# Cross-attention's first keys and queries made in the stage in front, and expert tables made in the stage that routes, in a joined decoder kernel

**Profiler page.** How to read it: one execution, slowest core, us unless ns; L and a number is a source line. 1 busy time by engine, 2 the same in 40 slices (tenths; PEclk the granted TensorE clock), 3 DMA queues, 4 the chain that set the end, 5 groups by cost and what they waited for, 6 DMA issues and landing times. The chain is left out here.

```text
span 1630.7 us, 37495 instructions
## 1 busy us (share of the span) xinstructions
PE 1310.9 (80%) x11474; PEld 1105.6 (68%) x11475; DVE 973.1 (60%) x3142; ACT 607.7 (37%) x1397; POOL 806.2 (49%) x845
## 2 busy tenths in 40 slices
PE   7999848999989259999999589499989993299930
PEld 6888737888878147877888478388879883156620
DVE  2777735777766524433334388477879883255536
ACT  1544513544545112222222199145444451133310
POOL 1222256677763263676550354566777742112246
PEclk7999959999998579999999799599999995589975
DMA  3000037766763260222200131476666641912223
GB/s 122 20 22 18 12 99 189 187 172 180 183 187 92 89 249 28 103 103 105 100 26 23 58 104 57 123 200 189 189 176 182 167 104 50 366 56 76 77 82 105
DMA packets 123779, 190.41 MB, mean 117 GB/s; under 512 B 36738, under 2 KB 108282, under 8 KB 121082
## 3 DMA queue, kind: packets, MB, share of 16 engines
q1 hardware_dynamic: 102046, 103.82, 22.1%
q10 hardware_dynamic: 12016, 48.18, 10.7%
q0 software_dynamic: 9584, 36.74, 6.5%
HBM read 133.99 MB, written 57.80 MB: 118 GB/s over the span
## 5 line engine op out<-in xcount | busy, mean ns | idle before, releaser
L1032 ACT ACTIVATE xa_pT<-xa_ps_t 121x400 f32<-121x400 f32 (+1 forms) x384 | 180.5, 504 | 194.8 <-PE xa_ps_t L875 190.3
L875 PE MATMUL xa_ps_t<-xa_qs,xa_ks 112*121 112x200 f32 (+1 forms) x768 | 157.2, 311 | 11.9 <-POOL xa_qs L777 9.8
L856 PE MATMUL xa_ps_s<-xa_ks,xa_qs 96*100 96x362 f32 x512 | 136.3, 348 | 24.1 <-DMA xa_qs<-qd 11.8
L777 POOL TENSOR_TENSOR xa_qs<-xa_nzT,xa_w_pick 16x800 fp32r<-16x800 f32 x64 | 98.5, 1539 | 101.7 <-ACT xa_nzT L1020 66.0
L875 PEld LDWEIGHTS xa_ps_t<-xa_qs,xa_ks 112*121 112x121 f32 (+1 forms) x768 | 129.1, 190 | 24.0 <-issue 8.4
L1090 DVE TENSOR_REDUCE xa_nmx<-xa_ps_s 100x2 f32<-100x722 f32 x128 | 115.0, 905 | 42.8 <-PE xa_ps_s L856 41.7
L1098 DVE CUSTOM_DVE_ANT_0 xa_junk<-xa_ps_s,xa_mb 100x361 bf16<-100x361 f32 x256 | 125.4, 529 | 11.8 <-issue 11.6
L1673 DVE TENSOR_TENSOR ff_h<-ff_ps_u,ff_rg 128x512 f32<-128x512 f32 x64 | 44.3, 692 | 121.0 <-PE ff_ps_u L1591 78.0
L1621 PE MATMUL ff_ps_y<-w_split,ff_hT_hi 128*128 x256 | 98.5, 418 | 7.1 <-DVE ff_hT_lo L1677 5.5
L836 POOL DMA_INDIRECT xs<-xa_xo,r_slot x64 | 65.8, 1028 | 72.4 <-DVE r_slot L1191 62.7
L2074 POOL TENSOR_TENSOR ff_rstd<-ff_ve,ff_minus_half 128x1 f32<-128x1 f32 x40 | 30.3, 758 | 135.2 <-DVE ff_ve L2180 135.2
(11 more groups left out here) (316 smaller groups left out, 3814.1 us busy)
## 6 DMA issues: line engine op xcount, KB each, us to landing
xa_ks<-kd ACTq DMA_DIRECT2D x192, 181.0 KB, 3.9
kd<-xa_kp SPq DMA_DIRECT2D x64, 362.0 KB, 3.5
w_raw<-in_ff_w POOLq DMA_DIRECT2D x4, 3072.0 KB, 10.3
xa_ctx<-in_ctxT SPq DMA_DIRECT2D x32, 361.0 KB, 4.5
xa_qs<-qd SPq DMA_DIRECT2D x192, 50.0 KB, 2.2
w_first<-in_ff_w POOLq DMA_DIRECT2D x3, 3072.0 KB, 10.4
ff_x<-xs SPq DMA_DIRECT2D x72, 128.0 KB, 2.0
ys<-ff_y SPq DMA_DIRECT2D x72, 128.0 KB, 1.7
```

The source lines that it names most:

```text
L777: pool.tensor_tensor(qs[k][rows, h, :, :, :].rearrange("p r g n -> p (r g) n"), nzT[h][rows, :].unsqueeze(1).to_broadcast([ONES, 8, ROWS]) ...
L856: done = pe.matmul(ps_s[0:ROWS, 2 * (p % 2) + r, 0:KEYS_EVEN], qs[at.slot(1)][0:PACK, p // 4, r, p % 4, :], ks[k][0:PACK, p, :], start=Tru ...
L875: done = pe.matmul(ps_t[0:kn, u % 2, g * 2 * ROWS:(g + 1) * 2 * ROWS], ks[k][0:PACK + ONES, 2 * t + g, k0:k0 + kn], qs[at.slot(0)][0:PACK ...
L1032: act.activation(pT[at.slot(0, 2)][0:kn, 4 * t:4 * t + 4, c, :], ps_t[0:kn, u % 2, 0:QUAD].rearrange("p (h n) -> p h n", h=4), ACT.Exp).th ...
```

**Timings so far.**

| | us |
|---|---|
| runs | 1624.7, 1634.78, 1640.8 (median 1634.78) |
| the profiled execution, time | 1632.41 |
| its span | 1630.7 |
| mean granted clock of TensorE | 0.897 |
| stage starts | first cross-attention 218.30, ff0 556.92, second cross-attention 1030.14, ff1 1381.49 |

**Computes.**

```python
x = _layernorm(x + _L0_attn_ref(x, ...))              # causal self-attention, rotary positions
x = _layernorm(x + _L0_xattn_ref(x, ctx, ctx, ...))   # q = x@wq.T+bq, k = ctx@wk.T+bk, v = ctx@wv.T+bv, softmax(q k / 4) v
x = _layernorm(x + _L0_ffn_ref(x, ...))               # 8 experts, top 2, relu(g)*u, inner size 1024
x = _layernorm(x + _L1_attn_ref(x, ...))              # state = decay_t*state + update_t, out = gate*state
x = _layernorm(x + _L1_xattn_ref(x, ctx, ctx, mask, ...))
x = _layernorm(x + _L1_ffn_ref(x, ...))               # 16 experts, top 2, layer norm and gelu inside, inner size 256
```

**Modification.**

1. A class `Lead` holds the tensors, semaphores and helper functions of the keys and queries. `self_attention` and `recurrence` get it and call the helpers in their own last iterations, with a PSUM bank that is free there (`lead.use`). So the first two sequences' keys and the first sequence's queries go through projection, split, store and packed load in the stage in front, and `cross_attention` starts its loops at `begin=-1`. The memsets go to POOL in iterations 1 to 3 of self-attention and 1 to 9 of the recurrence; the split of the weights goes from DVE to POOL.
2. The tables are cut in two. `TileTables` is now part of a cross-attention: count, tails and tile list are made there, and the fills are shared by SP, ACT and POOL in the proportion 3, 2, 3. `ChoiceTables` stays with the experts.
3. Semaphores of `Early` and its kin are cleared together with their stage's, and `early.end()`, `weights.end()` and `first.end()` with their barriers are gone.
4. Loads of the next stage's first two row blocks (`fetch_x`) are issued in iteration 3 or 2 instead of behind the loop. In ff1, `body` issues a tile's load ahead of `release(g)`.

```diff
-    def end(self):
-        self.nc.clear_and_free_semaphores(self.sems)
+    def end(self, *over):
+
+        self.nc.clear_and_free_semaphores(self.sems + [sem for one in over for sem in one.sems()])
         self.nc.all_engine_barrier()
...
@@ self_attention, SP
+                if isinstance(i, int) and i == 15:
+                    lead.store_k(sp, 0, lead.at(-3))
+                    lead.store_k(sp, 1, lead.at(-3))
+                if isinstance(i, int) and i == 16:
+                    lead.store_q(sp, lead.at(-2))
+                    lead.load_k(sp, 0, lead.at(-2))
+                    lead.load_k(sp, 1, lead.at(-2))
+                if isinstance(i, int) and i == 17:
+                    lead.store_k(sp, 0, lead.at(-2))
+                    lead.load_q(sp, lead.at(-2))
                 if at.on(-2):
                     need(sp, s["xo"], i - 1)
                     sp.dma_start(x_out[i - 2], xo[at.slot(-2, 2)][:, :]).then_inc(stored[at.slot(-2, 2)], 16)
...
@@ self_attention, PE
                     done.then_inc(s["prj1"], 1)
+                if isinstance(i, int) and i == 15:
+                    lead.project_keys(pe, 0, lead.at(-2))
                 if at.on(0):
                     bank_transposes(2, i)
+                if isinstance(i, int) and i == 15:
+                    lead.project_keys(pe, 1, lead.at(-2))
+                if at.on(0):
                     bank_transposes(3, i)
...
+                if isinstance(i, int) and i == 14:
+                    pe.wait_ge(s["q_sb"], SEQS)
+                    pe.wait_ge(s["k_sb"], SEQS)
+                    lead.project_keys(pe, 0, lead.at(-3))
+                    lead.project_keys(pe, 1, lead.at(-3))
...
@@ Lead
+    def project_keys(self, pe, m, at):
...
+        for c in range(KC):
+            for nw, nx in self.PARTS:
+                done = pe.matmul(self.bank[:, 0:KEYS_EVEN], self.wkr[nw][:, c, m * P:(m + 1) * P], self.cr[nx][at.slot(3)][:, c, :],
+                                 start=c == 0 and nw == nx, stop=c == KC - 1 and nw == 1)
+        done.then_inc(self.k_ps[m], 1)
...
@@ cross_attention
-            pipeline(pool, SEQS, 4, 3, SEQS - 4, body, ring=4)
-            for k in ring:
-                pool.wait_ge(sent[k], 32 * (SEQS // 4))
+            pipeline(pool, SEQS, 4, 3, SEQS - 4, body, ring=4, begin=-1)
+            tables.fill_tails(pool, xs, 2)
...
@@ recurrence
+                if isinstance(i, int) and i == 2:
+                    for k in both:
+                        sp.wait_ge(stored[k], 16)
+                    lead.early.fetch_x(sp, x_out)
+                    for n in (-3, -2):
+                        lead.load_mask(sp, lead.at(n))
...
+                if i in (2, 3):
+                    lead.clear_values(pool, i - 2)
+                if 4 <= i < 8:
+                    lead.clear_queries(pool, i - 4)
+                if i in (8, 9):
+                    lead.set_ones(pool, i - 8)
```

793 lines of the change are left out of this document (496 added, 297 removed).

**Effect.** The kernel now needs 2.8% less time.

The changed kernel took 1585.04 us (median of four runs, 1582.11 to 1589.83), the kernel before 1630.73 (the three runs of the table ahead of the prediction, and a fourth): a ratio of 0.9717, interval 0.9657 to 0.9777. That is faster by 46 us, inside the range, 10 us above the 1575 predicted. The profiled execution was the slowest of the four, 1589.83 (its span 1588.2), at a granted clock of 0.909; the other three stood at 0.913 to 0.920.

The account below looks back on a forecast made before the run. The prediction held that an engine is always busy in the steady loops and time is lost at stage starts. Its terms summed to -57.9 from the profiled 1632.4, giving 1574.5, predicted as 1575 us, range 1555 to 1602.

Parts of the forecast that it names:

- The prologues (-27.0, -27.7): Starts of both cross-attentions: scores become PE's first instruction, removing 27.0 and 27.7 us after 0.8 to 1.0 left each.
- rival (d): Cross-attention loops: TensorE stays at clock 0.50 without a prologue to keep it working, so slower; at most 5 us; chance 0.02.
- Self-attention (+6.5): Key and query work moved into self-attention's last iterations adds 6.5 us (4 to 10), SP's new issues counted as hidden.
- The recurrence (+13.1): Moved work in the recurrence adds 13.1 us (6 to 22): ACT's instructions count whole, POOL's where they overrun its gap.
- Rival (a): Recurrence: POOL becomes the bound, all its moved work on the chain, +35 in place of 13.1, 1597 us; chance 0.17.
- The lock: Recurrence: POOL's splits may hold DVE up by 1.4 us each; if half meet one, 10 us more, outside the sum.
- ff0 (-15.0, with -1.0): ff0's start: x tile issued early, first transposition at T+13, -15.0 us; two more barriers folded at its end, -1.0.
- ff1 (-18.4): ff1's start: six x tiles pass, SP waits for weights until T+35, tile 7's load goes at T+37.5: -18.4 us.
- The tails of the cross-attentions (+4.1, +7.5): Table fills moved to the ends of the cross-attentions add 4.1 us (3 to 6) and 7.5 us (5 to 10).
- The tables as a whole (-22.8): Tables and fills across ff0, ff1, the cross-attention tails and folded barriers: -22.8 us together.
- rival (c): Tables give little: tiles wait behind weights, fills cost their upper price, -7 in place of -22.8, 1590 us; chance 0.12.
- Rival (e): x tiles come quickly and the prologue leaves nothing: ff0 and ff1 at their best, less 10, 1564 us; chance 0.12.

Follow-up runs that it names:

- the run with the tails sorted: Changed kernel with query loads on ACT's queue, self-attention's bias stores and context split earlier, the recurrence's output rows stored before a key store: 1578.58 us, ratio 0.9678.
- the run with the differences ahead: Changed kernel with DVE's differences of the router's logits in ff0 put ahead of the weight splits: 1577.69 us, ratio 0.9675.
- the run with both leads inside: Changed kernel with key and query work of both cross-attentions back in their own prologues, leaving tables, fills and folded barriers: 1618.57 us, ratio 0.9908.
- the three edits: Changed kernel with ff0's router-logit differences first, ff1's last weight groups released later, ends of self-attention and recurrence sorted: 1570.71 us, ratio 0.9624.

**Why the prediction came out as it did.**

The time is in the range and the sign is right; the sum of -57.9 was 15 too large against the profiled execution (-42.5), and 12 against the medians (-45.7), since the profiled execution is the slowest of the four. By its steps:

- **The prologues (-27.0, -27.7)** held. The first scores stand at T+0.2 and T+0.3; with the lead taken out they stand at T+27.7 and T+28.6. I had left 0.8 to 1.0 for late pieces; none was late. The clock, rival (d): about 5 us at the lower level, as the prediction allowed, and no more; it falls.
- **Self-attention (+6.5)** measured +7.3, but in part from another place than the sum said. PE's last output matmul came 4.3 later (213.06 against 208.76). The other 3 lie in the tail (9.4 us from the last rows to the next stage, 6.4 before): 1.4 is the row of 1.79 beside POOL's subtraction, the rest SP's new issues and the landing of the last stores, which the prediction counted as hidden. They were not: the run with the tails sorted has 3.8.
- **The recurrence (+13.1)** measured +18.3. Up to iteration 13 the total was right: the sum has 3.5 + 1.6 + 0.5 + 4.1 = 9.7, and 0.4 + 9.2 = 9.6 was measured. The small clears, sized at 0.7, cost 0.4; the two of 16x2896, sized at 1.0 each, cost 2.3 (the interval of 7.74). So the gap of 1.40 ahead of the rstd is POOL's cover. Iterations 10 to 13 cost 0.1, 1.5, 1.5 and 3.8, together 6.9 where the sum has 0.8 + 1.6 + 0.5 + 4.1 = 7.0; how much of each is ACT's copies, POOL's splits or held DVE rows is not told apart, so the fit of the single terms may be luck. What lies behind has 2.5 for iterations 14 and 15 and 1.4 for the tail, less 0.5 for a barrier: 3.4, and 8.6 was measured. **The step that failed is the tail**: "where splits of 0.78 follow each other: 1.4". PE's projections and ACT's evictions ahead of the last output took 3.6 for the 2.5. From the last rows to the stage it is 5.0 for 0.9: 0.4 for the held DVE row (0.80 for 0.41), the rest for SP's issues and the landing of the last store behind the packed loads. The prediction had asked for SP's queue in self-attention and not here.
- **Rival (a), POOL as the bound of the recurrence**, didn't come: 18.3 and not 35. But it bounds two iterations, those of the large clears, and the run with six more clears shows how near it was in the others: one more POOL operation of 1.43 in an iteration counts whole.
- **The lock.** The row of 2.08 beside POOL's 1.91 was weighed for the recurrence only. It does hold there: `rec_gated`, 0.35 us long elsewhere, took 1.33 beside a split of 1.28 (990.47), and nine DVE rows of that stage were held by 6.0 us together. The price, which I had put at 10 us if half of the splits met one, is not measured. In the run with the differences ahead six rows were held by 2.9, and the recurrence was as long (127.1 for 127.2); so little of a hold-up reaches the stage's length here. The Trainium skill, page "SBUF — State Buffer", section "SBUF: two separate sides", says that the pair of ports shared by VectorE and GpSimd is locked for whole instructions, and for VectorE with two SBUF inputs only against a GpSimd operation that reads SBUF. The trace agrees for operations that read (8.89 beside 10.43, 1.33 beside 1.28). For a clear no run here shows it: no DVE instruction with two inputs in SBUF starts inside one.
- **ff0 (-15.0, with -1.0)** measured -10.4 in this execution, and -10.9 to -14.3 in eight others of the same ff0 code. The first transposition is at T+11.9 for T+13 predicted, so the step on the tile is right and a little better. **What failed is that the prediction stopped at the first tile.** It said that POOL's split of 10.43 comes next and left out that the change puts a two-input DVE instruction beside it. That was 8.89 us in DVE's program and 3.9 at the second tile, which gained 12.7 (T+36.6 to T+23.9) where the first gained 16.1. The rule and the row were in hand; they were not applied to this stage.
- **ff1 (-18.4)** measured -14.4. The order of events is the one predicted, but for one tile: seven pass where it had six, SP waits for the last groups, tile 7 goes out behind it. **The term mis-sized is the time of that wait**: SP came free at T+38.9 and not at T+35, the load went out 1.1 later and the tile was turned at T+42.2, not T+37.5, 4.7 late. Taking SP's wait away gave 3.1 of tile 7's delay back and no more.
- **The tails of the cross-attentions (+4.1, +7.5)**: by the lengths of the stages the first is smaller, since the stage measures -24.8 with a prologue of -27.6 (+2.8); the second is +9.5. Together 12.3 for 11.6, each only as good as these lengths are.
- **The tables as a whole (-22.8)** measured -15 (the run with both leads inside), and rival (c), -7, is not reached. Most of the missing 8 is ff0's held comparison (3.9) and ff1's late tile 7 (4.7). Rival (e) was not reached by the change itself; with the three edits it comes to 1570.7.

Open: why the run with the differences ahead gained 7 and not 4 us; what a held DVE row costs the recurrence; what holds tile 7's load back in ff1; how much of the profiled execution's distance from the median (1589.83 to 1585.04) is its clock.

**What to carry to other kernels.**

When a prologue is moved into the stage in front, its clears and projections in the steady loop cost about what their rows say (9.6 us for 9.7 here), but the stage's last iteration is the dear place (8.6 for 3.4): there the issues and the bytes ahead of the last store count until the stage ends. Small work that a change puts beside a long operation of another engine must be asked for a shared port before it is counted as free, in every stage and not only in the one under study. Where a load starts earlier, price its landing by what is in front of it in the queues, not by its issue.
